# A state-space mixer with a ternary feed-forward layer: the gate's half tile ahead of the product between chunks, and a new split of the closing work

**Trace summary.** One profiled execution on the slowest core, in us unless ns is written; L12 is line 12 of the kernel. 1 busy time (PEld: TensorE's weight loads), 2 busy tenths in 40 slices (PEclk: granted clock), 3 DMA queues, 4 the chain that ended last, 5 costly groups with the idle time before them and its releaser, 6 DMA issues. The chain is left out here.

```text
span 1853.6 us, 28577 instructions
## 1 busy us (share of the span) xinstructions
PE 1790.4 (97%) x9796; PEld 1415.6 (76%) x9796; DVE 1489.7 (80%) x2088; ACT 987.1 (53%) x2103; POOL 1253.8 (68%) x1195
## 2 busy tenths in 40 slices
PE   6999999999999999999999999999999999988996
PEld 5777777777777777777777777777777777776884
DVE  6688787887887887888788888887888878785778
ACT  5565555565555555555556565555555555543431
POOL 3766768677676767676768677676777776753433
PEclk9999999999999999999999999999999999999998
DMA  3432233232323232332323332323223323412211
GB/s 110 145 100 95 91 103 98 94 100 82 113 78 106 89 111 94 97 98 94 106 90 96 108 101 63 112 97 106 86 97 112 97 89 102 127 41 74 68 35 46
DMA packets 115167, 173.67 MB, mean 94 GB/s; under 512 B 13008, under 2 KB 76880, under 8 KB 110928
## 3 DMA queue, kind: packets, MB, share of 16 engines
q1 hardware_dynamic: 115024, 171.85, 29.4%
HBM read 166.44 MB, written 5.24 MB: 93 GB/s over the span
## 5 line engine op out<-in xcount | busy, mean ns | idle before, releaser
L635 ACT ACTIVATE abc<-abc,tabs 128x128 f32<-128x128 f32 x1024 | 312.7, 388 | 35.0 <-POOL abc L494 35.0
L819 DVE SCALAR_TENSOR_TENSOR xch<-psum,cw,xch 128x1023 f32<-128x1023 f32 x186 | 238.0, 1280 | 84.2 <-ACT xch L602 81.9
L1078 PE MATMUL psum<-xt_h,unit_wh 128*128 128x512 f32 (+1 forms) x664 | 260.8, 393 | 2.5 <-DVE xt_l L303 1.4
L1078 PE MATMUL psum<-xt_h,unit_wl 128*128 128x512 f32 (+1 forms) x664 | 258.5, 389 | 0.0
L1078 PE MATMUL psum<-xt_l,unit_wh 128*128 128x512 f32 (+1 forms) x664 | 258.3, 389 | 0.0
L494 POOL TENSOR_SCALAR_AFFINE_SELECT abc<-abc 128x1024 f32<-128x1024 f32 x128 | 173.2, 1353 | 108.6 <-DMA abc<-acs_scratch 108.5
L548 POOL TENSOR_TENSOR xdt<-xtok,tabs 128x512 f32<-128x512 f32 x128 | 194.1, 1516 | 59.4 <-ACT xtok L640 59.3
L846 DVE TENSOR_TENSOR abc<-abc,gb 128x1024 f32<-128x1024 f32 x128 | 214.8, 1678 | 23.4 <-ACT gb L643 21.0
L544 POOL TENSOR_TENSOR xdec<-xtok,tabs 128x512 f32<-128x512 f32 x112 | 138.0, 1232 | 119.3 <-ACT xtok L640 119.1
L1078 PE MATMUL psum<-out_wh,zt_h 128*128 128x512 f32 x512 | 213.9, 418 | 3.3 <-DVE zt_l L862 3.2
L1078 PE MATMUL psum<-xt_h,gate_wh 128*128 128x512 f32 x512 | 206.6, 403 | 0.0
(11 more groups left out here) (180 smaller groups left out, 4157.4 us busy)
## 6 DMA issues: line engine op xcount, KB each, us to landing
abc<-acs_scratch SPq DMA_DIRECT2D x128, 512.0 KB, 4.5
row_decay<-decay_scratch SPq DMA_DIRECT2D x224, 128.0 KB, 3.2
unit_raw<-w_unit SPq DMA_DIRECT2D x79, 256.0 KB, 2.8
raw<-w_out SPq DMA_DIRECT2D x16, 1026.0 KB, 7.6
raw<-w_gate SPq DMA_DIRECT2D x16, 1024.0 KB, 4.8
f_raw<-w_unit SPq DMA_DIRECT2D x20, 256.0 KB, 2.7
down_raw<-w_down SPq DMA_DIRECT2D x11, 256.0 KB, 3.0
acc<-x SPq DMA_DIRECT2D x2, 1024.0 KB, 6.6
```

Source lines behind the costliest of these rows:

```text
L635: last = act.activation(abc[c % 2][:, h, :], abc[c % 2][:, h, :], ACT.Exp, bias=tabs[half][:, 0, c, h:h + 1])
L819: dve.scalar_tensor_tensor(dst[:, j:TOK], prod[:, 0:TOK - j], w[:, 3 - j:4 - j], dst[:, j:TOK], ALU.mult, ALU.add).then_inc(sem["tap"], 1)
L1078: mm = pe.matmul(dst, a, b, start=(first and i == 0), stop=(last and i == n - 1))
```

**Starting point.**

| what | value |
|---|---|
| time, median of 3 | 1856.69 us (1850.74 to 1856.87) |
| profiled execution | 1855.33 us, its span 1853.6 us |
| granted TensorE clock, mean | 0.991 |
| busy: PE, DVE, POOL, ACT | 97%, 80%, 68%, 53% |
| idle of the PE weight loads before L1119 (waiting for sgate) | 15.1 us in 29 waits |
| closing loop, DVE instructions of one chunk, us: L1422, L1424, L1426, L1429 (truncation) | 0.43, 0.69, 0.69, 0.69 |
| L1461 (normalisation), L1452 and L1457 (two clips), L1473, L1477, L1479 (statistics) | 0.54, 0.68, 0.51, 0.68, 0.17, 0.15 |
| closing loop, DVE idle before L1422, ended by ACT mag L1415 | 0.42 us |
| distance of two down matmuls (L1487, L1488) | 0.23 us |
| first down matmul, last L1488 before the closing loop starts | 1795.35, about 1804.8 us |

**Task.**

```python
proj = norm(x) @ in_proj_w.T                        # gate, hBC, dt
hBC = silu(conv4(hBC));  dt = softplus(dt + dt_bias)
Y_diag = einsum('bclsh,bcshp->bclhp', G * L, x_dt)  # inside a chunk
Y_off = einsum('bclhn,bchpn->bclhp', C, states) * state_decay   # between chunks
y = rms_norm(Y_diag + Y_off + D * x) * norm_w * silu(gate)
x = x + layernorm(y @ out_proj_w.T)
...
inter_q = trunc(clip(silu(g) * u * 128, -128, 127))    # g, u from layernorm(x) / 128
down = inter_q @ w_down.T
out = trunc(clip(down * 128, -128, 127)).astype(int8)
return x + layernorm(out)
```

**Change tried.** In slots without a unit `yoff` now follows the gate's half tile, as it already does in slots with one. In the closing loop ScalarE reads the projection from PSUM itself (Abs with a scale of 128, and Sign), VectorE truncates, then clips once, then takes the statistics; a shift is made by GpSimd from mean and rstd, and the normalisation is an activation of ScalarE with that shift as bias. ScalarE normalises chunk c-1 behind Abs and Sign of chunk c.

```diff
@@ tensor, group @@
-                        elif c > 0:
-                            yoff()
                         if n + XT < PARTS:
                             gate_part(n + XT)
-                        if u is not None and c > 0:
+                        if c > 0:
                             yoff()
@@ ffn, gpsimd @@
                 pool.tensor_tensor(rstd[:, c:c + 1], veps[:, c:c + 1], mhalf[:, c:c + 1], ALU.pow).then_inc(sem["f_rstd2"], 1)
+                pool.wait_ge(sem["f_rstd2"], c + 1)
+                pool.tensor_scalar(shift[:, 0, c:c + 1], mv[:, c, 0:1], rstd[:, c:c + 1], -1.0, ALU.mult, ALU.mult
+                                   ).then_inc(sem["f_shift2"], 1)
@@ ffn, scalar @@
+            def out_norm(c):
+                act.wait_ge(sem["f_shift2"], c + 1)
+                act.activation(acc[:, c, :], acc[:, c, :], ACT.Identity, bias=shift[:, 0, c:c + 1], scale=rstd[:, c:c + 1]
+                               ).then_inc(sem["f_ln"], 1)
+
+            act.wait_ge(sem["f_q"], FT)
             for c in range(NCH):
-                act.wait_ge(sem["f_dv"], c + 1)
                 s = slice(512 * (c % 2), 512 * (c % 2) + 512)
-                act.activation(mag[:, s], v[:, s], ACT.Abs).then_inc(sem["f_dabs"], 1)
-                act.activation(sign[:, s], v[:, s], ACT.Sign).then_inc(sem["f_dsign"], 1)
+                act.wait_ge(sem["f_down"], c + 1)
+                if c >= 2:
+                    act.wait_ge(sem["f_dover"], c - 1)
+                act.activation(mag[:, s], psum[:, (c + 4) % 8, :], ACT.Abs, scale=128.0).then_inc(sem["f_dabs"], 1)
+                if c >= 2:
+                    act.wait_ge(sem["f_dq"], c - 1)
+                act.activation(sign[:, s], psum[:, (c + 4) % 8, :], ACT.Sign).then_inc(sem["f_dsign"], 1)
+                if c:
+                    out_norm(c - 1)
+            out_norm(NCH - 1)
@@ ffn, vector @@
-            def clip_top(c):
...
-            def clip_bottom(c):
...
-            def norm_int8(c):
...
-            clip_top(0)
-            clip_bottom(0)
-            for c in range(NCH):
-                truncate(acc[:, c, :], slice(512 * (c % 2), 512 * (c % 2) + 512), c, "d")
-                if c:
-                    norm_int8(c - 1)
-                if c + 1 < NCH:
-                    clip_top(c + 1)
+            for c in range(NCH):
+                s = slice(512 * (c % 2), 512 * (c % 2) + 512)
+                truncate(whole[:, s], s, c, "d")
                 dve.wait_ge(sem["f_dq"], c + 1)
+                dve.tensor_scalar(acc[:, c, :], whole[:, s], 127.0, -128.0, ALU.min, ALU.max).then_inc(sem["f_dclip"], 1)
+                dve.wait_ge(sem["f_dclip"], c + 1)
                 dve.bn_stats(bn[:, c, :], acc[:, c, :]).then_inc(sem["f_stats2"], 1)
-                if c + 1 < NCH:
-                    clip_bottom(c + 1)
...
-            norm_int8(NCH - 1)
```

More of the change, by code:

```diff
@@ L1301, in ffn @@
     xt_h, xt_l, bn, mv, veps, rstd, psum = (o[k] for k in ("xt_h", "xt_l", "bn", "mv", "veps", "rstd", "psum"))
-    w_unit, w_down, out, x1, main = (o[k] for k in ("w_unit", "w_down", "out", "x1", "sem"))
+    w_unit, w_down, out, x1, shift, main = (o[k] for k in ("w_unit", "w_down", "out", "x1", "shift", "sem"))
     NEXT = PRE + 10 * (GROUPS - 1) + XT
@@ L1310, in ffn @@
             "f_in0 f_in1 down0 down1 f_tanh f_gated f_v f_clip f_abs f_sign f_round f_over f_floor f_q f_dh f_dl "
-            "f_down f_dv f_dabs f_dsign f_dround f_dover f_dfloor f_dq f_stats2 f_veps2 f_rstd2 f_ln f_out stored"
+            "f_down f_dabs f_dsign f_dround f_dover f_dfloor f_dq f_dclip f_stats2 f_veps2 f_rstd2 f_shift2 f_ln f_out stored"
         ).split()
@@ L1444, in _ @@
             dve.wait_ge(sem["f_q"], FT)
-            def clip_top(c):
+            for c in range(NCH):
                 s = slice(512 * (c % 2), 512 * (c % 2) + 512)
[L1448 to L1452, removed]
-            def clip_bottom(c):
-                s = slice(512 * (c % 2), 512 * (c % 2) + 512)
-                dve.wait_ge(sem["f_v"], FT + c + 1)
-                dve.tensor_scalar(v[:, s], v[:, s], -128.0, None, ALU.max).then_inc(sem["f_dv"], 1)
-            def norm_int8(c):
-                dve.wait_ge(sem["f_rstd2"], c + 1)
-                dve.tensor_scalar(acc[:, c, :], acc[:, c, :], mv[:, c, 0:1], rstd[:, c:c + 1], ALU.subtract, ALU.mult
-                                  ).then_inc(sem["f_ln"], 1)
-            clip_top(0)
-            clip_bottom(0)
-            for c in range(NCH):
-                truncate(acc[:, c, :], slice(512 * (c % 2), 512 * (c % 2) + 512), c, "d")
-                if c:
-                    norm_int8(c - 1)
-                if c + 1 < NCH:
-                    clip_top(c + 1)
+                truncate(whole[:, s], s, c, "d")
                 dve.wait_ge(sem["f_dq"], c + 1)
+                dve.tensor_scalar(acc[:, c, :], whole[:, s], 127.0, -128.0, ALU.min, ALU.max).then_inc(sem["f_dclip"], 1)
+                dve.wait_ge(sem["f_dclip"], c + 1)
                 dve.bn_stats(bn[:, c, :], acc[:, c, :]).then_inc(sem["f_stats2"], 1)
-                if c + 1 < NCH:
-                    clip_bottom(c + 1)
                 dve.wait_ge(sem["f_stats2"], 2 * c + 1)
```

**Estimate beforehand.** TensorE was taken to bound almost the whole kernel (busy 97%), VectorE only the close. Terms: -7.7 + 17 - 3.6 = +6 us at most, taken as +2 to +3: 1859 us, range 1848 to 1867 us.

**After the run.** Change in run time: +0.55%.

The changed kernel takes 1864.89 us (median of 6 runs, 1863.63 to 1868.65) against 1853.83 for the kernel before on the same chip: a ratio of 1.0055, 95% interval 1.0039 to 1.0071. That is 10 us slower. The profiled execution has a span of 1863.3 us, against 1853.6.

What follows compares the result with a forecast made beforehand.

Steps and rivals of the forecast that it cites:

- The slots' loss: First head steps, slots without a unit: gate waits for ScalarE's gb copy, product costs 0.8 us behind; 2.1 a group, up to 17.
- The slots' gain in the second head step: No copy waited for, gate 0.8 us earlier, paying where TensorE waits for sgate: about 7 x 0.52 = 3.6 us.
- The 15.1 us in 29 waits: TensorE's waits for sgate, read as lying on the weight loads, 0.52 us each.
- The close's gain: Closing loop: VectorE sheds work, TensorE sets the pace, the end comes about 7.7 us earlier.
- VectorE's chunk of 4.2 us: Closing loop: VectorE's chunk start to start falls from 5.39 to about 4.2 us, below TensorE's 5.0.
- veps 8.2 us earlier: End of the close: veps ready near 1840 us instead of 1848.2.
- 0.7 for the shift: Close: a GpSimd instruction for the shift added behind veps, estimated at 0.7 us.
- the guess that other groups would copy earlier: Slots: some groups copy gb earlier than the one read, so +2 to +3 us instead of +6 at most.

**Why the loss in the slots was foreseen and the two gains were not.**

**The main cause of the 10 us.** With the gate's half tile first, TensorE waits for ScalarE to copy the B x C product out of bank 2, which the gate shares; before, the product between chunks (0.83 us) ran in that time. The changed kernel waits 14.5 us in 22 places there, each ended 0.1 us behind the end of that copy, and the product then costs its time behind the gate. The slots lose 12.1 us by it, and the close gains 2.4. With the old order in the slots and the new close the kernel took 1855.07 us, against 1864.89 for the changed kernel. With the gate first only in the second head steps, where this copy is not made, it took 1855.06. With only the copy moved 0.5 us forward and TensorE's order untouched it took 1857.28: the waits fell to 3.1 us, and the slots gave back 6.9 of their 12 us.

**The slots' loss: the mechanism was right, and its size per group nearly so.** The forecast was that the gate could start no earlier behind that copy, so that the product between chunks would cost its full 0.8 us, half absorbed in slot 2: 2.1 us a group, 17 in eight. Lined up by slot it was 0.80 - 0.67 in slots 2 and 3, 0.90 in slot 5 and 0.88 in slot 7: 1.9 us a group. The whole came to 12.1 and not 17, as a group cost a little less and the last one gave 1.2 us back: its slot 6 also has no unit, and the gate there filled a wait of 1.2 us for the new state, which the forecast had not counted.

**The slots' gain in the second head step failed.** It was forecast that a gate 0.8 us earlier would shorten TensorE's waits for sgate there, 3.6 us. It did not: with the gate first in those steps alone TensorE waited for sgate 6.1 us in 14 places, against 6.6 with the old order and the same close, and 5.8 before, and the slots took the same time. The step that failed is the reading of that wait. It names VectorE's instruction on sgate, and was taken for a wait for the gate. But VectorE gets to sgate late because of its own queue. At the end of slot 7 of a second head step of the kernel before, ScalarE's tanh of the gate was ready at 1076.16, and VectorE, busy without a gap, came to it at 1076.83:

```profile
1075.56 0.60 ACT L623 ACTIVATE sgate<-psum 128x512 f32<-128x512 f32 x1 [1.52 <-PE psum L1078]
```

```profile
1073.34 2.07 DVE L846 TENSOR_TENSOR abc<-abc,gb 128x1024 f32<-128x1024 f32 x1
1075.34 0.67 DVE L876 TENSOR_TENSOR acc<-acc,psum 128x512 f32<-128x512 f32 x1
1075.93 0.97 DVE L862 TENSOR_TENSOR zt_l<-z,zt_h 128x512 fp32r<-128x512 f32 x1
1076.83 0.68 DVE L868 SCALAR_TENSOR_TENSOR sgate<-sgate,psum 128x512 f32<-128x512 f32 x1
```

With the gate first in the second head steps alone, the same tanh was ready at 1075.45, and VectorE still came to it only at 1077.06:

```profile
1074.85 0.60 ACT L623 ACTIVATE sgate<-psum 128x512 f32<-128x512 f32 x1 [0.61 <-PE psum L1078]
```

```profile
1077.06 0.68 DVE L868 SCALAR_TENSOR_TENSOR sgate<-sgate,psum 128x512 f32<-128x512 f32 x1
```

TensorE waited 0.41 us there before and 0.45 with the gate first. The size was misread as well. The 15.1 us in 29 waits, given as idle time of the weight loads, count the waits twice: 9.3 us in 15 are of the weight loads and 5.8 us in 14 of the matmuls behind them. Only seven of the 14, 3.1 us in all, lie in the second head steps. The slots came to +12.1 us instead of 17 - 3.6 = 13.4; the two are close because a smaller loss stood beside a gain that was not there.

**The close's gain was mis-sized: 2.4 us instead of 7.7.** The term that failed is VectorE's chunk of 4.2 us, in which the single clip stood with 0.45. The clip takes 1.37 to 1.41 us in seven of eight chunks, the chunk 5.05 to 5.09, and VectorE keeps setting the pace. GpSimd's addition of the residual (1.26 us undisturbed) has begun 0.42 us ahead of it each time. Without that addition all eight clips took 0.43 us and the close 49.2 instead of 55.8 us; less the addition's own 1.3 us at the end, the hold-up cost 5.3 us, which is 7.7 - 2.4. Without it the chunk took 4.1 us and VectorE waited for TensorE's products, as forecast. The prices had been read from a loop in which the addition met other instructions: a clip out of PSUM, the statistics, and only the start of the second clip, which took 0.51 to 0.55 us for it instead of 0.41 to 0.43. The forecast's own terms, veps 8.2 us earlier less 0.7 for the shift, make 7.5 and not 7.7; the 0.7 had no measurement behind it, and the shift took 0.26 us in the last chunk, while all that follows veps grew by 0.4 us.

By the Trainium skill, page "SBUF — State Buffer", section "Who interferes with whom", VectorE's tensor_scalar can run in a mode that takes the port pair it shares with GpSimd, and whichever of the two is second then blocks fully until the first ends. The traces agree with a clip that is held and not slowed in proportion: it ends 0.28 to 0.29 us behind the addition, whether it met 1.1 us of it (the clip at 1824.71 ends at 1826.12, the addition at 1825.83) or 0.2 us, as in the kernel before (1838.23 and 1837.94). That the shared ports are what holds it was not tested by a run.

**The median forecast was too low for one more reason.** The terms as written summed to +6 us, and the likeliest time was then set at +2 to +3 above the median of before, on the guess that other groups would copy earlier than the one that was read. Hardly any does: 22 of the 24 places have the wait, in all eight groups, 15 of them of 0.66 to 0.73 us and 7 of 0.57 to 0.61. The measured +10 (+11.1 by the medians) is +12.1 - 2.4 by stages; with the forecast's own slots and the real close the sum would have been 13.4 - 2.4 = +11. That the time still fell into the range of 1848 to 1867 us is partly luck: a loss 4.9 us too large stood against two gains that were 3.6 and 5.3 us too large. The measured ratio lies just beyond the 0.5% within which the forecast put 0.72 of its chance, on the side that it gave 0.15, and the interval (1.0039 to 1.0071) leaves open which of the two it is.

**What to carry to other kernels.**

Before two pieces of work on a bound engine change places, look at what each of them waits for at the moment it would start: the piece that is ready fills the time of a copy that the other needs, and in the profile before that copy shows as no wait at all. A wait for another engine's result shrinks only if that engine is itself waiting for what comes earlier; look whether it idles ahead of the instruction named. When work is moved to VectorE and GpSimd at once, place the instructions of both on one time line, as a price read from one neighbourhood doesn't hold in another.

**What the runs showed of the hardware.**

- A 128x512 float32 tensor_scalar of VectorE from SBUF to SBUF took 0.43 us alone, 1.37 to 1.41 when a GpSimd tensor_tensor on SBUF had begun 0.42 us ahead of it, and 0.51 to 0.55 when it met only the last 0.2 to 0.3 us of one. VectorE's tensor_tensor that was already running when the addition began kept its 0.69; GpSimd's addition took up to 1.54 there instead of 1.26.
- A matmul that waited for ScalarE's copy started 0.10 us behind the copy's end in the trace, in all 22 places, and the profile put the wait down to "issue", without a name.
